# Graph attention on one core: edge lists spread with a ScalarE sign matrix and halved differences instead of a VectorE 0/1 matrix

## The chip, the core and the metric

One core of a Trainium2 chip runs the whole program. Engines are called PE (TensorE matmul), PEld (its weight loads), DVE (VectorE), ACT (ScalarE), POOL (GpSimd) and SP (SyncE, which here only issues DMAs). The metric is the device time of one execution in microseconds (us), lower is better.

## The reference

`x` is 8192 x 128 and `adj` is an 8192 x 8192 matrix of zeros and ones in float32 (256 MB), with about five ones in each column (density 0.00049, plus the diagonal). Four heads of 32 features.

```python
h = jnp.maximum(_layernorm(x, axis=-1), 0.0)
h_prime = (h @ weight.T).reshape(n, heads, f_out)
alpha_src = jnp.sum(h_prime * att_src, axis=-1)
alpha_dst = jnp.sum(h_prime * att_dst, axis=-1)
C = alpha_src[None, :, :] + alpha_dst[:, None, :]
adj_t = adj.T[..., None]
tau = adj_t * jnp.exp(jnp.maximum(0.2 * C, C))
att_weights = tau / jnp.sum(tau, axis=1, keepdims=True)
z = jnp.einsum('mnh,nhf->mhf', adj_t * att_weights, h_prime)
return x + z.reshape(n, heads * f_out) + bias
```

## The kernel before

The work has three parts. A first part (to about 60 us) makes the node table: layer norm, projection, `alpha_src` and `h_prime` rows written to DRAM as `node_table`. The main part reads all of `adj` once, finds the few ones, and gathers only the rows they name. A dense fallback runs only when a flag says that some list did not fit; with these inputs it does not run.

**The stream.** `adj` is cut into 8 bands of 1024 columns (targets), each band into 16 chunks of 2 MB. SP issues the 128 loads into `ring`, four buffers. Two conditions stand before load n: chunk n-4 has been packed by PE (its buffer is free) and chunk n-2 has landed (two in flight, line 345). In the last band the chunks are cut by columns instead (`LAST = (4, 2, 1, 1)`: eight chunks for the first four 128-column tiles, four for the next two, two each for the last two), so that the first tiles are complete early; their pieces in DRAM are 2048, 1024 and 512 bytes long.

**Packing.** For each chunk PE multiplies by powers of two (L473, `ps_codes`), which turns 16 rows of ones and zeros into one number. ACT copies them to `codes` (L633, L645 in the last bands): 512 codes for each target.

**A pair** is two tiles of 128 targets; there are 32, four to a band, numbered 0 to 31 here. For each pair DVE does:

- `find_codes` and `decode` (L840 to L921): the non-zero codes and, from their bits, a list of up to 16 sources for each target in `lists`; `degree` counts them.
- PE `offsets` (L497): one small matmul with the matrix `before`, which gives each target the number of edges of the targets ahead of it (its first edge, `C_OFF`).
- DVE `list_edges` (L928 to L944): copies the offset and `alpha_dst` into the row, and makes `of_target`, a 128 x 768 matrix with a 1 where edge e belongs to target t: one is_ge (L941) and one is_lt times the first (L944) for each of the two tiles.
- PE `spread` (L506): `of_target` transposed times the row (list, offset, `alpha_dst`, a one-hot of the target: 149 columns) in six matmuls a tile, so that each edge has its target's row in `ps_edge`. ACT `keep_edges` (L671) copies it to `edge_rows`.
- DVE `pick_sources` (L958 to L974): the edge's own source out of the list, to `src_idx`. POOL `gather` (L421): 12 indirect DMAs, 128 rows each, from `node_table`.
- DVE `logits`, ACT `exponentials` (L677), DVE `weigh` (L996, L1000), PE `sum_edges` (L521) to `ps_sum`, DVE `finish` (L1012 to L1025), ACT `store` (L686).

**Order.** The order on each engine is written out by hand as software pipelining. In the slot of pair q, DVE does find and decode of q, pick of q-1, finish of q-3, logits and weigh of q-2, list of q. PE does, between the four packs of the next band (three in band 6, and in band 7 all that are left in its first slot): offsets of q after the first, `sum_edges` of q-2 after the second, and the two `spread` of q after the last. ACT copies the codes of each pack, does store of q-3 and exponentials of q-2 after the second, and `keep_edges` of q at the end. Pair 31 is done in two halves of one tile, and its gathers are two sets of six.

`finish` of q waits until the store of q-1 has landed, since `z_out` has one buffer. The pair's exponentials feed `weigh`, which DVE can't start earlier.

## Time and profile before

| what | value |
|---|---|
| time, median of 3 runs | 912.21 us (911.34 to 914.24) |
| the profiled execution's own time | 907.84 us |
| its span, first to last instruction | 906.2 us |
| DVE, PE, POOL, ACT busy, share of the span | 72%, 53%, 52%, 14% |
| `adj` stream lands from about 20 us to | 809 us |
| behind the last landing of the stream | 97 us |

The profiled execution was 4.4 us below the median of the runs; 1.64 us of its time lie outside its span. The shares are averages over the two stages with different limits: the stream up to 809 us, and the work behind it.

### The profile page before, as it was taken

The page shows a single profiled execution, that of the slowest core. Times are in us where ns is not written, and L with a number is a line of the kernel's source. Part 1 is how long each engine was busy: PE and PEld are TensorE (multiplying, and loading weights), DVE is VectorE, ACT ScalarE, POOL GpSimd, SP SyncE. Part 2 cuts the span into 40 slices and gives each one's busy share as a digit, 9 for nine tenths or more (in the row PEclk, how much of TensorE's full clock was granted, in tenths as well). Part 3 has the DMA queues.
Part 4 walks back from the last instruction along what each step waited for, and adds up shares of the span by engine and source line. Part 5 has one row for each costly group of instructions (what it writes and reads, how often), then busy time and mean ns, then how long its engine had stood idle before and what let it go on. Part 6 is the DMA issues. An engine that isn't in the chain of part 4 may idle for free.

```text
span 906.2 us, 17736 instructions
## 1 busy us (share of the span) xinstructions
PE 479.6 (53%) x5897; PEld 455.0 (50%) x5897; DVE 655.7 (72%) x2282; ACT 129.6 (14%) x278; POOL 474.6 (52%) x420
## 2 busy tenths in 40 slices
PE   0555524564556656666666456656555545543344
PEld 0454414464556656655556455645555445543344
DVE  5622168686887688768885888678776888878883
ACT  1222101111111111111111111111111111101100
POOL 0343302754665466665555466536654666555574
PEclk9977555676775575556666677657777777768767
DMA  8999999999999999999999999999999999851111
GB/s 238 410 398 400 392 405 405 392 398 398 393 388 389 394 383 393 386 368 382 389 380 384 392 395 390 382 366 381 386 382 372 372 350 303 217 139 38 41 44 36
DMA packets 118230, 304.71 MB, mean 336 GB/s; under 512 B 10471, under 2 KB 44295, under 8 KB 118144
## 3 DMA queue, kind: packets, MB, share of 16 engines
q1 hardware_dynamic: 95856, 273.31, 80.6%
q0 software_dynamic: 13568, 26.08, 9.1%
q10 hardware_dynamic: 8720, 4.20, 1.6%
q8 instruction: 51, 0.84, 0.4%
q14 instruction: 35, 0.29, 0.1%
HBM read 299.25 MB, written 8.52 MB: 340 GB/s over the span
## 4 chain that ended last, share of the span: by engine, by line
DMA 77%; DVE 7%; issue 7%; POOL 5%; SPq 2%; PE 1%; ACT 0%; POOLq 0%; DVEq 0%; ACTq 0%
DMA ring<-in_adj 75%; POOL gathered L421 5%; DMA gathered<-node_table,src_idx 2%; SPq L328 1%; DVE of_target L944 1%; DVE codes_left L846 1%; DVE top_at L844 1%; PE ps_edge L506 1%; DVE top_at L855 1%; DVE top_code L840 0%; DVE top_code L851 0%; SPq L358 0%; DVE of_target L941 0%; SPq L330 0%; PE ps_edge L521 0%
## 5 line engine op out<-in xcount | busy, mean ns | idle before, releaser
L421 POOL DMA_INDIRECT gathered<-node_table,src_idx x384 | 441.5, 1150 | 342.0 <-DVE src_idx L974 195.1
L521 PE MATMUL ps_sum<-gathered,edge_rows 128*128 128x132 f32 x744 | 161.2, 408 | 131.8 <-DVE gathered L1000 131.8
L521 PEld LDWEIGHTS ps_sum<-gathered,edge_rows 128*128 128x128 f32 x744 | 154.1, 313 | 134.8 <-DVE gathered L1000 134.8
L473 PE MATMUL ps_codes<-pack_w,ring 128*128 128x8 bf16 x4096 | 124.1, 167 | 136.3 <-DMA ring<-in_adj 134.2
L473 PEld LDWEIGHTS ps_codes<-pack_w,ring 128*128 128x128 bf16 x4096 | 123.1, 101 | 145.0 <-issue 116.7
L506 PE MATMUL ps_edge<-lists,of_target 128*128 128x149 f32 x768 | 155.0, 369 | 37.9 <-ACT edge_rows L671 34.5
L506 PEld LDWEIGHTS ps_edge<-lists,of_target 128*128 128x128 f32 x768 | 138.5, 249 | 46.5 <-issue 43.0
L633 ACT COPY codes<-ps_codes 128x256 f32<-128x256 f32 x112 | 42.0, 375 | 363.7 <-PE ps_codes L473 354.0
L671 ACT COPY edge_rows<-ps_edge 128x894 f32<-128x894 f32 x64 | 57.9, 905 | 173.9 <-PE ps_edge L506 173.9
L840 DVE MAX8 top_code<-codes 128x8 f32<-128x512 f32 x64 | 41.3, 686 | 48.2 <-ACT codes L633 44.1
L944 DVE SCALAR_TENSOR_TENSOR of_target<-edge_no_sb,edge_end,of_target 128x768 f32<-128x768 uint16 x64 | 65.2, 1018 | 2.3
L1000 DVE TENSOR_TENSOR gathered<-gathered 128x1536 f32<-128x1536 f32 (+1 forms) x33 | 56.5, 1711 | 1.1
L497 PE MATMUL ps_misc<-degree,const_sb 128*128 128x2 f32 (+1 forms) x66 | 15.7, 307 | 74.5 <-DVE degree L916 74.5
L497 PEld LDWEIGHTS ps_misc<-degree,const_sb 128*128 128x128 f32 x66 | 13.2, 249 | 76.9 <-DVE degree L916 76.9
L851 DVE MAX8 top_code<-codes_left 128x8 f32<-128x512 f32 x64 | 41.3, 686 | 4.9 <-DVE codes_left L846 2.6
L855 DVE FIND_INDEX8 top_at<-top_code,codes_left 128x8 uint32<-128x512 f32 x64 | 43.1, 685 | 0.0
L844 DVE FIND_INDEX8 top_at<-top_code,codes 128x8 uint32<-128x512 f32 x64 | 43.1, 684 | 0.0
L846 DVE MATCH_REPLACE8 codes_left<-top_code,codes 128x512 f32<-128x512 f32 x64 | 42.8, 675 | 0.0
L941 DVE TENSOR_SCALAR of_target<-edge_no_sb,lists 128x768 f32<-128x768 uint16 x64 | 39.6, 618 | 1.1
L406 POOL TENSOR_TENSOR x_all<-x_all,edge_rows 128x512 f32 x16 | 20.5, 1280 | 28.7 <-DVE of_target L798 28.3
L265 DVE COPY gathered<-ps_edge 128x264 f32<-128x264 f32 x12 | 5.2, 433 | 36.4 <-PE ps_edge L462 36.4
L996 DVE TENSOR_TENSOR gathered<-tau,most_tau 128x48 f32<-128x48 f32 (+1 forms) x33 | 7.0, 211 | 33.3 <-ACT tau L677 33.3
(115 smaller groups left out, 464.8 us busy)
## 6 DMA issues: line engine op xcount, KB each, us to landing
ring<-in_adj SPq DMA_DIRECT2D x128, 2048.0 KB, 11.3
gathered<-node_table,src_idx POOLq DMA_INDIRECT x384, 2.6
out<-z_out ACTq DMA_DIRECT2D x31, 128.0 KB, 7.7
node_table<-gathered POOLq DMA_DIRECT2D x12, 264.0 KB, 7.1
node_table<-codes_left POOLq DMA_DIRECT2D x2, 264.0 KB, 6.8
node_table<-edge_rows POOLq DMA_DIRECT2D x2, 264.0 KB, 7.3
lists<-in_eye SPq DMA_DIRECT2D x4, 64.0 KB, 3.5
edge_no_sb<-in_edges SPq DMA_DIRECT2D x1, 192.0 KB, 4.4
```

Source lines behind the costliest of these rows:

```text
L421: pool.indirect_dma_start(gathered[:, u, b, 0:ROW], None, table[:, :], bass.IndirectOffsetOnAxis(src_idx[:, u, b:b + 1], 0), bounds_check= ...
L473: last = pe.matmul(ps_codes[:, stage, at_code:at_code + GPT], halves[:, t, b, :, 1], pack_w[:, :], start=True, stop=True)
L506: last = pe.matmul(ps_edge[:, e // 3, (e % 3) * LW:(e % 3 + 1) * LW], of_target[:, b, e * P:(e + 1) * P], lists[:, u, b, :], start=True, s ...
L521: last = pe.matmul(sums[:, b * VAL:(b + 1) * VAL], edge_rows[:, u, block, C_HOT:LW], gathered[:, u, block, HEADS:], start=(e == 0), stop=( ...
L633: nc.scalar.copy(codes[:, buffer, :, c * CT * GPT:(c + 1) * CT * GPT], ps_codes[:, c % STAGES, 0:STAGED].rearrange("p (b n) -> p b n", b=WIDE)
L671: nc.scalar.copy(edge_rows[:, u, b * BLOCKS:(b + 1) * BLOCKS, :].rearrange("p (k b) c -> p k b c", k=2), edge_view(ps_edge)).then_inc(S["e ...
L840: st.mark(v.max(first[b], codes_of[b]))
L844: st.mark(v.max_index(top_at[:, b, 0:TOP], first[b], codes_of[b]))
L846: last = v.match_replace(codes_left[:, b, :], first[b], codes_of[b], 0.0)
L855: st.mark(v.max_index(top_at[:, b, TOP:SLOTS], second[b], codes_left[:, b, :]))
L944: v.scalar_tensor_tensor(of_target[:, b, :], edge_no, edge_end[:, b:b + 1], of_target[:, b, :], ALU.is_lt, ALU.mult).then_inc(S["of_target ...
L1000: v.tensor_tensor(rows, rows, weight_of.unsqueeze(3).to_broadcast([P, count, HEADS, FO]), ALU.mult).then_inc(S["weighted"], 1)
```

## The change

`of_target` is now made by ACT: the sign of (edge number + 0.5 - offset of target t), which is +1 for all targets whose edges begin at or before e, and -1 for the others. A matrix of signs times the plain rows would give a mixture; so the rows that it multiplies, `row_steps`, hold half of the difference between each target's row and the next one's (the last row's takes the first one's sum instead), and the signed sum of these is the row of the edge's own target. PE makes the differences from `lists`, `degree` and `alpha_dst` in five matmuls a pair (`steps`) in place of one (`offsets`); ACT copies 23 columns a tile to `row_steps` (`keep_steps`) and then does two Sign activations. The one-hot part of `row_steps` is constant and is loaded once. `list_edges` is gone; two of its small maxima (`over_lists`, `over_edges`) stay on DVE, in `decode` and `pick_sources`.

The order changes with it. DVE does logits of q-2 ahead of finish of q-3. PE does `spread` of tile 0, `sum_edges` of q-2 and `spread` of tile 1 all after the slot's second pack, ahead of the third. ACT does keep_steps of q and exponentials of q-2 after the first pack, and keep_edges of q, then store of q-3, after the second. At the start `edge_no` (192 KB) is no longer loaded, but `consts` grows from 158 to 1182 columns (79 KB to 591 KB) and four `hot_steps` of 64 KB stand in place of three `eye`. The lists of instructions hold three ACT table loads before and three now, all ahead of the pairs or at the first exponential.

```diff
@@ sync, at the start
-            sp.dma_start(edge_no, edges).then_inc(S["consts_in"], 16)
...
-                    if (u, b) != (0, 0):
-                        sp.dma_start(lists[:, u, b, C_HOT:LW], eye).then_inc(S["consts_in"], 16)
+                    sp.dma_start(row_steps[:, u, b, STEPS:], hot_steps).then_inc(S["consts_in"], 16)
@@ tensor
-            def offsets(at, part=None):
+            def steps(at, part=None):
...
                 pe.wait_ge(S["degree_ready"], q + (1 + n))
-                pe.wait_ge(S["lists_done"], q + (1 + n))
-                pe.matmul(ps_misc[:, tiles], before, degree[:, tiles], start=True, stop=True
+                if not isinstance(q, int) or q + n >= 1:
+                    pe.wait_ge(S["steps_kept"], q + n)
...
+                pe.matmul(found[:, tiles, 0], minus_before, degree[:, u, tiles], start=True, stop=True)
+                pe.matmul(found[:, tiles, 1], ones, degree[:, u, tiles], start=True, stop=True)
+                pe.matmul(found[:, tiles, ROW_AT + C_OFF], offset_step, degree[:, u, tiles], start=True, stop=True)
+                pe.matmul(found[:, tiles, ROW_AT + C_DST:STEPS], row_step, dst, start=True, stop=True)
+                pe.matmul(found[:, tiles, ROW_AT:ROW_AT + SLOTS], row_step, lists[:, u, tiles, :], start=True, stop=True
                           ).then_inc(S["offset_done"], 1)
...
-                                     of_target[:, b, e * P:(e + 1) * P], lists[:, u, b, :], start=True, stop=True)
+                                     of_target[:, b, e * P:(e + 1) * P], row_steps[:, u, b, ROW_AT:], start=True, stop=True)
...
                     if c == 0:
-                        offsets(at)
-                    if c == 1 and (s is None or s >= 2):
-                        sum_edges(lagged(at, 2))
-                for b in range(PAIR):
-                    spread(at, b)
+                        steps(at)
+                    if c == 1:
+                        spread(at, 0)
+                        if s is None or s >= 2:
+                            sum_edges(lagged(at, 2))
+                        spread(at, 1)
@@ scalar
+            def keep_steps(at, part=None):
...
+                act.wait_ge(S["offset_done"], q + (1 + n))
+                if not isinstance(q, int) or q >= 2:
+                    act.wait_ge(S["edges_spread"], 2 * q - 2)
+                nc.scalar.copy(row_steps[:, u, tiles, 0:STEPS],
+                               ps_misc[:, 0:PAIR * STEPS].rearrange("p (b c) -> p b c", c=STEPS)[:, tiles, :]
+                               ).then_inc(S["steps_kept"], 1)
+                act.wait_ge(S["steps_kept"], q + (1 + n))
+                if not isinstance(q, int) or q >= 1:
+                    act.wait_ge(S["edges_spread"], 2 * q)
+                for b in range(tiles.start, tiles.stop):
+                    nc.scalar.activation(of_target[:, b, :], edge_mid, ACT.Sign, bias=row_steps[:, u, b, 0:1]
+                                         ).then_inc(S["of_target_ready"], 1)
...
+                    if c == 0:
+                        keep_steps(at)
+                        if s is None or s >= 2:
+                            exponentials(lagged(at, 2))
                     if c == 1:
+                        for b in range(PAIR):
+                            keep_edges(at, b)
                         if s is None or s >= 3:
                             store(lagged(at, 3))
-                        if s is None or s >= 2:
-                            exponentials(lagged(at, 2))
-                keep_edges(at)
@@ vector
-            def list_edges(at, part=None):
...
-                v.tensor_copy(lists[:, u, tiles, C_OFF], ps_misc[:, tiles])
-                v.tensor_tensor(edge_end[:, tiles], ps_misc[:, tiles], degree[:, tiles], ALU.add
-                                ).then_inc(S["lists_done"], 1)
...
-                for b in both:
-                    v.tensor_scalar(of_target[:, b, :], edge_no, lists[:, u, b, C_OFF:C_OFF + 1], None, ALU.is_ge
-                                    ).then_inc(S["first_found"], 1)
...
-                    v.scalar_tensor_tensor(of_target[:, b, :], edge_no, edge_end[:, b:b + 1], of_target[:, b, :],
-                                           ALU.is_lt, ALU.mult).then_inc(S["of_target_ready"], 1)
...
+                if s is None or s >= 2:
+                    logits(lagged(at, 2))
                 if s is None or s >= 3:
                     finish(lagged(at, 3))
                 if s is None or s >= 2:
-                    logits(lagged(at, 2))
                     weigh(lagged(at, 2))
-                list_edges(at)
@@ host: the constants
+    before = (p[:, None] < p[None, :]).astype(np.float32)
+    row_step = 0.5 * (eye - np.roll(eye, 1, axis=1))
+    row_step[P - 1, 0] = 0.5
+    consts[:, slice(*cols["minus_before"])] = -before
+    consts[:, slice(*cols["offset_step"])] = before @ row_step
```

On PE, the slots of pairs 28 and 29 (the first two of the last band), before: L473 is a pack, L497 `offsets`, L521 `sum_edges`, L506 `spread` of both tiles.

```order
L473 MATMUL ps_codes<-pack_w,ring 128x8 x32
L497 MATMUL ps_misc<-degree,const_sb 128x2
L473 MATMUL ps_codes<-pack_w,ring 128x8 x32
L521 MATMUL ps_sum<-gathered,edge_rows 128x132 x12
L473 MATMUL ps_codes<-pack_w,ring 128x8 x64
L506 MATMUL ps_edge<-lists,of_target 128x149 x12
L497 MATMUL ps_misc<-degree,const_sb 128x2
L521 MATMUL ps_sum<-gathered,edge_rows 128x132 x12
L506 MATMUL ps_edge<-lists,of_target 128x149 x12
```

The same place now: L474 is a pack, L501 to L505 `steps`, L514 `spread`, L529 `sum_edges`; the slot of pair 28 and the first of pair 29.

```order
L474 MATMUL ps_codes<-pack_w,ring 128x8 x32
L514 MATMUL ps_edge<-row_steps,of_target 128x149 x6
L529 MATMUL ps_sum<-gathered,edge_rows 128x132 x12
L514 MATMUL ps_edge<-row_steps,of_target 128x149 x6
L474 MATMUL ps_codes<-pack_w,ring 128x8 x64
L501 MATMUL ps_misc<-degree,const_sb 128x2
L502 MATMUL ps_misc<-degree,ones 128x2
L503 MATMUL ps_misc<-degree,const_sb 128x2
L504 MATMUL ps_misc<-alpha_dst,const_sb 128x2x4
L505 MATMUL ps_misc<-lists,const_sb 128x2x16
L514 MATMUL ps_edge<-row_steps,of_target 128x149 x6
L529 MATMUL ps_sum<-gathered,edge_rows 128x132 x12
```

The last two packs of the program (x64) stood ahead of both spreads of pair 28, and now stand behind them, and ahead of the matmuls that pair 29's signs wait for.

On ACT, the end of pair 28's slot and the slots of pairs 29 and 30, before: L645 copies codes, L671 is `keep_edges`, L686 `store`, L677 the exponentials.

```order
L645 COPY codes<-ps_codes 128x256 x2
L671 COPY edge_rows<-ps_edge 128x894 x2
L686 DMA out<-z_out 128x2x128
L677 ACTIVATE tau<-logit 128x48
L671 COPY edge_rows<-ps_edge 128x894 x2
L686 DMA out<-z_out 128x2x128
L677 ACTIVATE tau<-logit 128x48
L671 COPY edge_rows<-ps_edge 128x894 x2
```

The same place now: L655 copies codes, L681 and L688 are `keep_steps`, L702 the exponentials, L696 `keep_edges`, L711 `store`.

```order
L655 COPY codes<-ps_codes 128x256 x2
L681 COPY row_steps<-ps_misc 128x2x23
L688 ACTIVATE of_target<-const_sb,row_steps 128x768 x2
L702 ACTIVATE tau<-logit 128x48
L696 COPY edge_rows<-ps_edge 128x894 x2
L711 DMA out<-z_out 128x2x128
L681 COPY row_steps<-ps_misc 128x2x23
L688 ACTIVATE of_target<-const_sb,row_steps 128x768 x2
L702 ACTIVATE tau<-logit 128x48
L696 COPY edge_rows<-ps_edge 128x894 x2
L711 DMA out<-z_out 128x2x128
```

The exponentials of a slot now stand behind its signs, and its store behind both copies of the spread edges.

## Rows read from the trace of the kernel before

**Rows 1.** The page: span, DMA busy tenths in 40 slices, stream loads

```profile
span 906.2 us, 17736 instructions
...
DMA  8999999999999999999999999999999999851111
...
ring<-in_adj SPq DMA_DIRECT2D x128, 2048.0 KB, 11.3
```

**Rows 2.** Waits of SP's queue: who, for whom, us in total, times, longest

```profile
SPq L358 <- DMA ring<-in_adj: 507.9, 98, 7.3
...
SPq L358 <- PE ps_codes L473: 1.1, 1, 1.1
```

**Rows 3.** Chain that ended last, around 809 us: start, length, what

```profile
787.14 21.86 DMA ring<-in_adj
...
810.13 3.20 PE ps_edge L506 x12
...
817.18 0.19 DVE place L958
```

**Rows 4.** DVE in order of time, slot of pair 30 and behind: start, length

```profile
826.85 1.29 DVE L840 MAX8 top_code<-codes 128x8 f32<-128x512 f32 x2 [0.17 <-DVE of_target L944]
...
837.85 0.19 DVE L916 TENSOR_REDUCE degree<-is_src 128x2 f32<-128x32 f32 x1
...
839.91 0.17 DVE L974 SCALAR_TENSOR_TENSOR src_idx<-src_next,no_edge 128x12 uint32<-128x12 f32 x1
...
842.42 1.76 DVE L1000 TENSOR_TENSOR gathered<-gathered 128x1536 f32<-128x1536 f32 x1
...
847.99 0.69 DVE L840 MAX8 top_code<-codes 128x8 f32<-128x512 f32 x1 [0.17 <-DVE of_target L944]
...
858.93 0.21 DVE L984 TENSOR_TENSOR logit<-gathered,edge_rows 128x48 f32<-128x48 f32 x1 [1.88 <-DMA gathered<-node_table,src_idx]
...
860.89 0.17 DVE L974 SCALAR_TENSOR_TENSOR src_idx<-src_next,no_edge 128x12 uint32<-128x12 f32 x1
```

**Rows 5.** Groups of instructions by form: busy us, mean ns | idle before

```profile
L944 DVE SCALAR_TENSOR_TENSOR of_target<-edge_no_sb,edge_end,of_target 128x768 f32<-128x768 uint16 x64 | 65.2, 1018 | 2.3
L671 ACT COPY edge_rows<-ps_edge 128x894 f32<-128x894 f32 x64 | 57.9, 905 | 173.9 <-PE ps_edge L506 173.9
...
L941 DVE TENSOR_SCALAR of_target<-edge_no_sb,lists 128x768 f32<-128x768 uint16 x64 | 39.6, 618 | 1.1
...
L677 ACT ACTIVATE tau<-logit 128x48 f32<-128x48 f32 x31 | 7.5, 243 | 51.3 <-DVE logit L987 49.1 <-issue 1.9
...
L653 ACT ACTIVATE edge_rows<-ps_misc 128x512 f32<-128x512 f32 x8 | 5.0, 626 | 0.0
```

**Rows 6.** PE in order of time around the last pack, and one `sum_edges`

```profile
809.13 0.99 PE L473 MATMUL ps_codes<-pack_w,ring 128*128 128x8 bf16 x32 [7.80 <-DMA ring<-in_adj]
809.98 3.33 PE L506 MATMUL ps_edge<-lists,of_target 128*128 128x149 f32 x12
...
844.23 4.48 PE L521 MATMUL ps_sum<-gathered,edge_rows 128*128 128x132 f32 x24 [5.55 <-DVE gathered L1000]
```

**Rows 7.** Busy time by stretch: PE, PEld, DVE, ACT, POOL, then granted PE clock

```profile
810.00:813.30 3.30, 3.30 (x17) 2.95 (x14) 0.93 (x7) 0.37 (x1) 0.00 (x0) 0.51 0.01 2
814.40:816.20 1.80, 1.75 (x14) 1.78 (x14) 0.00 (x0) 0.00 (x0) 0.00 (x0) 1.00 0.00 0
```

**Rows 8.** POOL in order of time: first and last gather issue behind pair 30's indices

```profile
861.96 2.00 POOL L421 DMA_INDIRECT gathered<-node_table,src_idx  x1 [4.19 <-DVE src_idx L974]
...
894.53 1.00 POOL L421 DMA_INDIRECT gathered<-node_table,src_idx  x1 [0.30 <-issue]
```

**Rows 9.** Stores of line 686, issue to landing: whole run, and from 800 us

```profile
DMA to landing us min/median/max: 1.6/7.7/12.3
...
DMA to landing us min/median/max: 1.6/1.9/3.4
```

**Rows 10.** ACT in order of time: the square root at the start

```profile
25.63 0.26 ACT L625 ACTIVATE edge_rows<-edge_rows 128x64 f32<-128x64 f32 x1 [17.36 <-DVE edge_rows L777]
```

More of the change, by code:

```diff
@@ L68, in const_layout @@
 def const_layout(n_codes):
-    widths = [("before", P), ("slot", SLOTS), ("edge_of", BLOCKS), ("pack", GPT)]
+    widths = [("minus_before", P), ("offset_step", P), ("row_step", P), ("edge", EDGES), ("slot", SLOTS), ("edge_of", BLOCKS), ("pack", GPT)]
     at, cols = 0, {}
@@ L75, in const_layout, with gat_kernel @@
     return cols, at
-def gat_kernel(nc, x, adj, weight, att_src, att_dst, bias, eye, consts, edges, masks, out, force_dense=False):
+def gat_kernel(nc, x, adj, weight, att_src, att_dst, bias, eye, consts, hot_steps, masks, out, force_dense=False):
     N, F = x.shape
@@ L566, in _ @@
                 pack_last(done, done + 1)
-                offsets(at)
+                steps(at)
                 pack_last(done + 1, done + 2)
+                spread(at, 0)
                 sum_edges(lagged(at, 2))
+                spread(at, 1)
                 pack_last(done + 2, done + more)
-                for b in range(PAIR):
-                    spread(at, b)
             here = [Pair(BANDS - 1, (BANDS - 1) % 2, pair) for pair in range(BP)]
@@ L1074, in _ @@
             weigh(lagged(last, 2))
-            list_edges(last, 0)
             steps = find_codes(last, 1)
@@ L1078, in _ @@
             pick_sources(last, 0)
-            list_edges(last, 1)
             finish(lagged(last, 2))
@@ L1140 @@
     eye = np.eye(P, dtype=np.float32)
[L1141 to L1142 removed]
+    before = (p[:, None] < p[None, :]).astype(np.float32)
[3 more added lines that the diff above has]
+    consts[:, slice(*cols["offset_step"])] = before @ row_step
+    consts[:, slice(*cols["row_step"])] = row_step
+    consts[:, slice(*cols["edge"])] = np.arange(EDGES) + 0.5
     consts[:, slice(*cols["slot"])] = np.arange(SLOTS)
```

113 lines of the change are left out of this document (58 added, 55 removed).

## The prediction, written before the changed kernel had run

> **What bounds the kernel now.** First the page [rows 1]: the DMA engines are busy nine tenths or more in nearly every slice until about 790 us of the 906.2 us span, and one or two tenths behind that. So there are two stages, and DVE's 72% says little of either. Next, what SP's queue waits for before it issues a load of the stream [rows 2]: 98 times, 507.9 us in all, for an earlier load to land, that is 5.2 us each, and once, 1.1 us, for PE. The condition on PE stands ahead of the one on the landing, so 5.2 us is also the mean time by which packs were done before they were needed. The stream runs at the pace of its transfers; work taken off DVE there has nothing to give back.
>
> The last chunk lands at 787.14 + 21.86 = 809.0 us [rows 3], 97 us before the end. The chain shows what hangs on it: PE packs, and only then spreads pair 28, which DVE had waited for at L958 (817.18). From there DVE's slots follow one another; the slot of pair 30 starts at 826.85 [rows 4]. Pair 30's own indices come at 860.89. POOL then waits no more for DVE: it had waited 4.19 us for them and issues 24 gathers from 861.96 to 895.53 [rows 8]. So the end is the time of pair 30's indices + (906.2 - 860.9) = + 45.3 us, and the question is how much earlier these indices come.
>
> **DVE's part.** `list_edges` runs from the end of L1000 at 844.18 to 847.99 [rows 4], 3.8 us a pair; its two is_ge and two is_lt are 2 x (0.618 + 1.018) = 3.3 us of that [rows 5]. Two small maxima stay, about 0.15 us. Over 32 pairs 117 us leave DVE. In 28 of them the stream hides this: worth nothing. Of the last four each is worth up to 3.65 us, if nothing else is late.
>
> **The order of PE in pair 28's slot.** Before, both spreads stood behind the last pack; now they stand ahead of the last two. Pair 28's edges no longer wait for 809.0. But pair 29's `steps` do: they stand behind that pack, and the exponentials of pair 27 stand behind pair 29's signs on ACT, and `weigh` of 27 behind these on DVE. So the slot of pair 30 starts after this new chain, from the last landing:
> - pack: starts 809.13, 0.99 us [rows 6], to 810.1.
> - `steps`: five matmuls, each recorded as two. A spread's 12 records took 3.33 us here [rows 6] at a granted clock of 0.51, the 1.2 GHz level, and 1.76 us just behind at 1.00, 2.4 GHz [rows 7]: 0.28 or 0.147 us each. PE will have waited for the chunk as before, so I take the low level: 10 x 0.28 = 2.8 us, to 812.9. The other end is 1.5 us.
> - the copy of 2 x 23 columns: no such row; the small activation of 48 columns takes 0.24 [rows 5]. With the hand-overs 0.35, to 813.25.
> - two signs of 768 columns: no such row. ACT's 512 columns take 0.626, its 894 columns 0.905 [rows 5]; on the line between them 0.81. Two: 1.6, to 814.85; the ends are 1.25 and 1.8. The slope is for reads from PSUM, the sign reads SBUF.
> - exponentials 0.24 [rows 5] and a hand-over, to 815.15; `weigh` 0.21 + 1.76 and gaps, 2.05, to 817.2 (L1000 in [rows 4]); pair 30's `find_codes` 0.17 behind: 817.4.
>
> The row shows what ACT takes per column; the Trainium skill has a figure for just this form. ScalarE: Activation LUTs, What ACT_TABLE_LOAD costs, states about 280 ns + 0.833 ns per column for an activation with a bias per partition, which would be 0.92 us for 768 columns; the sum would end 0.2 us later. The same page's Rules for kernel authors speak against the change: relu, max, add and mul belong on VectorE, not ScalarE. For this operation the rows say otherwise: a tile's matrix took VectorE 0.618 + 1.018 = 1.64 us in two passes, and one ScalarE pass comes out at 0.81. No row here shows a Sign.
>
> Pair 30's slot thus starts at 817.4 instead of 826.85, 9.4 us earlier. What DVE must have done by then (decode of 29, pick of 28) needs no late chunk: I reckon it done near 803, since the slot of pair 29 began at 799.5 before and loses a `list_edges` in each of the slots ahead of it.
>
> **From there to pair 30's indices.** Find and decode of 30 and pick of 29: 839.91 - 826.85 = 13.1, plus 0.15: 830.6. Pair 29's gather and its landing, to L984: 858.93 - 839.91 = 19.0 (DVE waited 1.88 for it): 849.6. Pick of 30: 860.89 - 858.93 = 2.0: 851.6. Here the last `list_edges` (of pair 30) is hidden by the gather, so it gives nothing.
>
> What is late next: `store` of pair 27 now stands on ACT behind both copies of pair 30's edges, and `finish` of 28 waits for its landing, with the decode of 31's first tile queued behind it on DVE. Pair 30's degree is ready at 817.4 + 11.2 = 828.6 [rows 4]; steps 2.8, copy and signs 1.9, exponentials 0.3: 833.6; `weigh` to 835.6; `sum_edges` 4.5 to 5 [rows 6]: 840.6; the second spread 1.8 and its copy 0.9: 843.3; the store 0.4 and 1.6 to 1.9 to land, as it did behind 800 us [rows 9]: 845.4. Then 1.0 for the rest of `finish`, and 3.7 for the decode: 850.1, against 849.6 for the gather. So this costs about 0.4 (0.5 with rounding), and pair 30's indices come at 852.0, 8.9 us earlier. Were the landing the 7.7 us of the run's median, it would cost 5.8 more.
>
> **The start.** 591 - 79 - 192 + 64 = 384 KB more come on SP's queue ahead of the stream. The stream moves 2048 KB in (809 - 20) / 128 = 6.2 us (two in flight, 11.3 from issue to landing [rows 1] is near twice that), so 384 KB are 1.2 us. But the first pack hangs on the layer norm, whose square root starts at 25.63, when DVE's statistics are ready [rows 10]; the constants should have landed by then. Chunk 4 waits for that pack, so part of the 1.2 is absorbed: I take 0.5, with 0 and 1.5 as ends.
>
> **Sum.** 8.9 - 0.5 = 8.4 us off the span: 906.2 - 8.4 = 897.8; with 1.64 outside it 899.4 for the execution profiled. That execution lay 4.4 below the median of the runs, and the median is what is compared: 912.2 - 8.4 = **903.8 us**. Its own range: steps 1.3 less, signs 0.35 less or 0.2 more, start 0.5 less or 1.0 more, last landing 1 us earlier or 2 later, and 1 us of the runs' own spread: 900.5 to 908.
>
> **Rivals.**
> - Packs too late (slower). In every slot of the stream, `spread` of tile 1 (1.8 us at full clock, up to 3.3) now stands between `sum_edges` and the third pack, and `weigh` may come 0.8 later, since the exponentials stand behind copy and signs (4.9 after the degree, while pick, logits and finish take 4.2). So the third pack is 2.6 to 4.1 later than before. The mean margin is 5.2 [rows 2], so it should be hidden; the gather of the second slot of a band makes that margin smaller. It decides from the point where lateness passes the margin. One us beyond it in each of 24 looped slots would be 903.8 + 24 = 928; in one slot of four 910. Chance 0.10 for slower, 0.06 for about 910.
> - The store's landing stays near 7.7 us in the tail: 903.8 + 5.8 = 909.6. Against it: nothing but gathers and stores runs there, and all its landings behind 800 were at most 3.4 [rows 9]. Chance 0.04.
> - Something else sets pair 27's `weigh`: its gather. Pair 27's indices come about 786, its twelve gathers take 17, and the landing, beside narrow stream pieces, was up to 9 us for one pair: 812, near to 815.15. If DVE is also one slot later than I reckon, the tail gains 4 instead of 9: 908.5. Chance 0.10.
> - All of DVE's cut counts in the tail, because steps and signs are quick and the last landing comes earlier: 3.65 for each of four pairs is 14.6, so 898. The gather of pair 29 speaks against it. Chance 0.08.
> - The sign matrix doesn't give exact lists and the dense fallback starts: it reads `adj` again, which took 789 us in the stream, so over 1690 us. The halves of whole numbers are exact in float32. Chance 0.01.
>
> The forecast has 0.61. A measurement of this kernel can tell about 0.3%, 2.7 us, from no change. Faster by more (below 909.5): 0.61, 0.08, 0.10, and half of 0.04: 0.81, of which I give 0.02 back for what I overlooked: 0.79. Within 0.3%: 0.11. Slower: 0.10. The range 899 to 911 leaves out the slow case and part of the fast one.
>
> **What would show it.** Right: no `of_target` rows on DVE and signs of 0.8 us on ACT; SP waiting for PE no more than some us in all; the last landing at 808 to 811; between it and pair 30's find the chain pack, steps, copy, signs, exponentials, weigh, in 8.4 us; pair 30's indices near 852; POOL without a wait of over a microsecond behind them; 45 us from there to the end. Wrong: waits of SP's queue for packs in the loop, or a last landing later than 812 (the slow rival); DVE waiting in `finish` for a store, or at pair 27's `logits` for its gather.

## The result, and the profile after

The changed kernel took 901.17 us (median of 4 runs, 900.05 to 903.04) against 912.35 for the kernel before (4 runs): a ratio of 0.9877, 95% interval 0.9854 to 0.9901. That is 11.2 us less, where 8.4 had been forecast (903.8), inside the forecast's range of 900.5 to 908. Its profiled execution took 901.52 us with a span of 899.9 us, so this one lies on its median, where the profiled execution of before lay 4.4 us under its own.

The page of the changed kernel: span, then DMA busy tenths, the stream's loads, and the group of the signs (busy us, mean ns | idle before).

```profile
span 899.9 us, 18028 instructions
...
DMA  8999999999999999999999999999999999882121
...
L688 ACT ACTIVATE of_target<-const_sb,row_steps 128x768 f32<-128x768 f32 x64 | 56.4, 927 | 1.2 <-ACT row_steps L681 0.2
...
ring<-in_adj SPq DMA_DIRECT2D x128, 2048.0 KB, 11.8
```

The DMA line reads as in [rows 1]: the same stream with the same work behind it. VectorE is busy 61% of the span and no longer 72%; a Sign takes 0.927 us.

What SP's queue waits for now (columns as in [rows 2]):

```profile
SPq L359 <- DMA ring<-in_adj: 485.3, 97, 8.3
...
SPq L310 <- PE ps_codes L474: 26.8, 9, 5.3
```

The wait for landings is still 5.0 us a time (485.3 / 97), but nine waits for packs, 26.8 us in all, have come in. Before, the same line (the loop's wait for packs) had two:

```profile
SPq L307 <- PE ps_codes L473: 3.4, 2, 2.1
```

With the two small lines beside it, SP waited for packs 8.9 us in five waits before and 30.4 us in twelve now.

The chain that ended last, from the last two landings on (start, length, what):

```profile
789.76 24.94 DMA ring<-in_adj
814.70 0.14 issue
814.84 0.99 PE ps_codes L474 x32
815.83 0.42 PE ps_misc L501 x2
...
817.54 0.48 PE ps_misc L505 x2
818.05 0.21 ACT row_steps L681
818.28 1.76 ACT of_target L688 x2
820.04 0.14 ACT tau L702
820.20 0.22 DVE gathered L1014
...
822.12 1.29 DVE top_code L881 x2
```

This answers to [rows 3]. Where before a spread of pair 28 and its copy hung on the last landing, now it is the pack, five small matmuls, a copy, two signs, the exponentials of pair 27 and its `weigh`; the slot of pair 30 starts at 822.12, 7.4 us behind the landing at 814.70. Before it was 826.85 - 809.0 = 17.9 us behind [rows 3, 4].

VectorE in order of time, the last slot (start, length, and in brackets what it waited for), and POOL's first issue for pair 30 and the last of all:

```profile
849.23 0.42 DVE L1036 TENSOR_TENSOR z_out<-ps_sum,rden 128x256 f32<-128x256 f32 x1 [4.51 <-DMA out<-z_out]
...
853.72 0.20 DVE L1002 TENSOR_TENSOR logit<-gathered,edge_rows 128x48 f32<-128x48 f32 x1
855.74 0.17 DVE L992 SCALAR_TENSOR_TENSOR src_idx<-src_next,no_edge 128x12 uint32<-128x12 f32 x1
```

```profile
856.81 0.99 POOL L422 DMA_INDIRECT gathered<-node_table,src_idx  x1 [4.34 <-DVE src_idx L992]
...
888.27 1.00 POOL L422 DMA_INDIRECT gathered<-node_table,src_idx  x1 [0.31 <-issue]
```

VectorE waits 4.51 us in `finish` of pair 28 for pair 27's store (in the chain that ended last: `847.24 1.97 DMA out<-z_out`), and then finds pair 29's gather landed, with no wait before L1002. Pair 30's indices come at 855.74, and the end is 899.9 - 855.74 = 44.2 us behind them, against 45.3 before.

### The profile page after: what moved, and what is told of

Same layout as the page of the kernel before. It is cut to its first block, busy times and chain, and to the rows that moved or that the text cites. A ratio compares the mean times of both kernels' runs of the same rounds, so it can differ in the third digit from the quotient of the medians.

```text
span 899.9 us, 18028 instructions
## 1 busy us (share of the span) xinstructions
PE 506.9 (56%) x6161; PEld 484.0 (54%) x6161; DVE 544.9 (61%) x2055; ACT 188.2 (21%) x375; POOL 443.6 (49%) x420
## 4 chain that ended last, share of the span: by engine, by line
DMA 88%; issue 3%; SPq 2%; DVE 2%; PE 2%; POOL 2%; ACT 0%; POOLq 0%; DVEq 0%; ACTq 0%
DMA ring<-in_adj 87%; POOL gathered L422 2%; SPq L331 1%; PE ps_edge L514 1%; PE ps_sum L529 0%; SPq L359 0%; SPq L333 0%; PE ps_edge L529 0%; ACT of_target L688 0%; DMA gathered<-node_table,src_idx 0%; SPq L339 0%; DMA out<-z_out 0%; DVE top_at L896 0%; DVE top_at L885 0%; DVE codes_left L887 0%
## 5 line engine op out<-in xcount | busy, mean ns | idle before, releaser
L422 POOL DMA_INDIRECT gathered<-node_table,src_idx x384 | 410.4, 1069 | 366.3 <-DVE src_idx L992 223.8
L474 PE MATMUL ps_codes<-pack_w,ring 128*128 128x8 bf16 x4096 | 122.5, 167 | 208.9 <-DMA ring<-in_adj 202.2
L474 PEld LDWEIGHTS ps_codes<-pack_w,ring 128*128 128x128 bf16 x4096 | 119.3, 101 | 217.7 <-issue 156.1
L514 PE MATMUL ps_edge<-row_steps,of_target 128*128 128x149 f32 x768 | 165.5, 386 | 44.5 <-ACT edge_rows L696 34.9
L514 PEld LDWEIGHTS ps_edge<-row_steps,of_target 128*128 128x128 f32 x768 | 148.4, 265 | 51.3 <-issue 40.4
L529 PE MATMUL ps_sum<-gathered,edge_rows 128*128 128x132 f32 x744 | 117.7, 329 | 18.7 <-DVE gathered L1018 18.7
L529 PEld LDWEIGHTS ps_sum<-gathered,edge_rows 128*128 128x128 f32 x744 | 115.9, 244 | 21.7 <-DVE gathered L1018 21.6
L696 ACT COPY edge_rows<-ps_edge 128x894 f32<-128x894 f32 x64 | 57.9, 904 | 260.3 <-PE ps_sum L529 188.9
L501 PE MATMUL ps_misc<-degree,const_sb 128*128 128x2 f32 (+1 forms) x66 | 18.0, 342 | 75.4 <-DVE degree L957 75.4
L501 PEld LDWEIGHTS ps_misc<-degree,const_sb 128*128 128x128 f32 x66 | 15.4, 290 | 77.5 <-DVE degree L957 77.5
L688 ACT ACTIVATE of_target<-const_sb,row_steps 128x768 f32<-128x768 f32 x64 | 56.4, 927 | 1.2 <-ACT row_steps L681 0.2
L1002 DVE TENSOR_TENSOR logit<-gathered,edge_rows 128x48 f32<-128x48 f32 (+1 forms) x33 | 6.8, 206 | 66.9 <-DMA gathered<-node_table,src_idx 66.9
L681 ACT COPY row_steps<-ps_misc 128x46 f32<-128x46 f32 (+1 forms) x33 | 6.5, 197 | 135.0 <-PE ps_misc L505 135.0
```

What stands on the lines that cost most here:

```text
L422: pool.indirect_dma_start(gathered[:, u, b, 0:ROW], None, table[:, :], bass.IndirectOffsetOnAxis(src_idx[:, u, b:b + 1], 0), bounds_check= ...
L474: last = pe.matmul(ps_codes[:, stage, at_code:at_code + GPT], halves[:, t, b, :, 1], pack_w[:, :], start=True, stop=True)
L514: last = pe.matmul(ps_edge[:, e // 3, (e % 3) * LW:(e % 3 + 1) * LW], of_target[:, b, e * P:(e + 1) * P], row_steps[:, u, b, ROW_AT:], sta ...
L529: last = pe.matmul(sums[:, b * VAL:(b + 1) * VAL], edge_rows[:, u, block, C_HOT:LW], gathered[:, u, block, HEADS:], start=(e == 0), stop=( ...
L688: nc.scalar.activation(of_target[:, b, :], edge_mid, ACT.Sign, bias=row_steps[:, u, b, 0:1]).then_inc(S["of_target_ready"], 1)
L696: nc.scalar.copy(edge_rows[:, u, b * BLOCKS:(b + 1) * BLOCKS, :].rearrange("p (k b) c -> p k b c", k=2), edge_view(ps_edge)).then_inc(S["e ...
```

## Experiments

Each ratio is to the kernel before, run beside it on the same chip. The runs fell into three batches, in which before took 913.5, 908.2 and 910.4 us (the first two batches on the same chip), so the ratios are compared, not the times. The changed kernel was measured twice: 0.9877 and 0.9858. A single move is worth little more than the distance between these two, so where one is judged, the length of its tail, from the last landing to the end of the span, is given too. Landings, slots and waits are from the profile of each run.

### The kernel before once more

No edit.

> The kernel before once more, unchanged, for a second profile. Theory (its first profiled execution was a lucky one, 4.4 us below its median, and what varies is when the stream ends): the last landing falls between 809 and 815 us, and from there to the end it is 97 us again, give or take 1. Rival (the work behind the stream varies): the last landing at 809 again and more than 99 us behind it. Time 1.000 of the kernel before either way.

Measured: 1.0002 (0.9987 to 1.0017), span 910.9. The chain:

```profile
789.41 24.01 DMA ring<-in_adj
```

The last landing is at 813.4 and the end 97.5 us behind it. So in these two profiles the work behind the stream is steady (97.2 and 97.5), and what differs is the end of the stream, which came early in the first. Beside this second one the changed kernel's last landing, 814.7, is 1.3 us later, and its tail of 85.2 us is 12.3 shorter: 11.0 us together, near the 11.2 of the medians. The tail is the part that repeats: a second profile of the changed kernel (below) has its last landing at 809.7 and a tail of 85.6.

### Only the order around the last packs, with VectorE's matrix

```diff
                 sum_edges(lagged(at, 2))
+                for b in range(PAIR):
+                    spread(at, b)
                 if first:
                     pack_last(LEFT + 2, CHUNKS)
-                for b in range(PAIR):
-                    spread(at, b)
...
                 exponentials(lagged(at, 2))
+                keep_edges(at)
                 if at.pair == 0:
                     keep_last_codes(LEFT + 2, CHUNKS)
-                keep_edges(at)
```

> The kernel before, with VectorE's 0/1 matrix, and only pair 28's two spreads and the copies of their edges moved ahead of the last two packs, on PE and ACT (the slot of one pair out of 32). Theory (the order in that slot is a cause by itself): VectorE's wait of 6.15 us for pair 28's edges goes, the slot of pair 30 starts 6.2 us earlier after the last landing, time about 906.2, ratio 0.993. Rival (only the 3.65 us a pair that leave VectorE count): no change, ratio 1.000.

Measured: 905.33 us, 0.9909 (0.9879 to 0.9939). VectorE in order of time, the start of `pick_sources` of pair 28: first in the unchanged kernel's second profile,

```profile
821.61 0.18 DVE L958 TENSOR_TENSOR place<-const_sb,edge_rows 128x12 f32<-128x12 f32 x1 [8.05 <-ACT edge_rows L671]
...
831.28 1.29 DVE L840 MAX8 top_code<-codes 128x8 f32<-128x512 f32 x2 [0.17 <-DVE of_target L944]
```

then with the two lines moved:

```profile
813.73 0.18 DVE L958 TENSOR_TENSOR place<-const_sb,edge_rows 128x12 f32<-128x12 f32 x1
...
823.40 0.70 DVE L840 MAX8 top_code<-codes 128x8 f32<-128x512 f32 x1 [0.17 <-DVE of_target L944]
```

The wait for pair 28's edges, 8.05 us here, is gone, and the slot of pair 30 starts 7.9 us earlier. The last pack, at 813.15, no longer stands ahead of anything VectorE waits for in that slot. One slot's order, with nothing taken off VectorE, gives 8.1 us (0.9909; its interval allows 5.6 to 11), where the change gives 11.2; the rival (no change) is out.

What binds now is VectorE itself. The chain that ended last no longer touches the last landing: it runs through the slots of pairs 28 and 29 on VectorE, where no wait is over 0.5 us, with `list_edges` in them:

```profile
819.93 0.54 DVE of_target L941
820.50 1.03 DVE of_target L944
```

So the 3.65 us a pair that the change takes off VectorE lie on the path here, once the order has been moved.

### The changed kernel with that order put back

```diff
                 if first:
-                    pack_last(LEFT + 1, LEFT + 2)
+                    pack_last(LEFT + 1, CHUNKS)
                 spread(at, 0)
                 sum_edges(lagged(at, 2))
                 spread(at, 1)
-                if first:
-                    pack_last(LEFT + 2, CHUNKS)
...
                 if at.pair == 0:
-                    keep_last_codes(LEFT + 1, LEFT + 2)
+                    keep_last_codes(LEFT + 1, CHUNKS)
                 for b in range(PAIR):
                     keep_edges(at, b)
                 store(lagged(at, 3))
-                if at.pair == 0:
-                    keep_last_codes(LEFT + 2, CHUNKS)
```

> The changed kernel with pair 28's two spreads put back behind the last two packs, nothing else. Theory (the gain hangs on that order, and the new chain of steps, signs and exponentials is longer than what it replaced once pair 28 stands in front of it): both spreads, a sum_edges of 3 to 5 us and a copy stand ahead of pair 29's steps, so the slot of pair 30 starts 8 to 11 us later than in the changed kernel; time about 911, ratio to before 0.998. Rival (what counts is the work taken off VectorE): time at most 3 us above the changed kernel's 901.2.

This is not quite the order of the kernel before: there `sum_edges` stood ahead of the last two packs, and here it stands behind them, between the two spreads.

Measured: 911.05 us, 0.9969 (0.9950 to 0.9989). The chain that ended last:

```profile
787.93 24.77 DMA ring<-in_adj
...
812.83 1.00 PE ps_codes L474 x32
813.83 3.19 PE ps_edge L514 x12
817.02 3.75 PE ps_sum L529 x24
...
821.84 1.77 PE ps_edge L514 x12
...
823.69 0.91 ACT edge_rows L694
```

and VectorE behind it:

```profile
824.63 0.16 DVE L968 TENSOR_TENSOR over_edges<-over_edges,row_steps 128x2 f32<-128x2 f32 x1 [23.72 <-ACT edge_rows L694]
```

VectorE idles 23.7 us for pair 28's edges, and the slot of pair 30 starts 829.96 - 812.70 = 17.3 us behind the landing, 9.8 more than in the changed kernel. The 3.65 us a pair that leave VectorE are spent waiting: with this order the sign matrix keeps 0.3% of the 1.2%. That is too low for the arithmetic alone, since the 3.75 us of `sum_edges` stand in this chain and not in that of the kernel before; without them the loss would be some 3.75 us, or 0.4%, smaller (an estimate from that row). The tail is 911.4 - 812.7 = 98.7 us in this profile, whose execution took 2 us more than the median: it shows none of the 0.3%.

### Signs made twice

```diff
+                if isinstance(q, int) and q >= PAIRS - 3:
+                    for b in range(tiles.start, tiles.stop):
+                        nc.scalar.activation(spare_signs[:, 2 * (q - PAIRS + 3) + b, :], edge_mid, ACT.Sign, bias=row_steps[:, u, b, 0:1])
                 for b in range(tiles.start, tiles.stop):
                     nc.scalar.activation(of_target[:, b, :], edge_mid, ACT.Sign, bias=row_steps[:, u, b, 0:1]
```

> The changed kernel with two more Sign activations of the same size, to a spare tile, ahead of the signs of pairs 29, 30 and 31 (1.8 us a pair more on ACT). Theory (the chain behind the last landing runs through the signs of pair 29, and again through those of pair 30 by the store that finish waits for): 1.8 to 3.6 us more than the changed kernel, so 903 to 904.8, ratio to before 0.990 to 0.992. Rival (ACT is 79% idle, signs are off the path): under 0.5 us more.

Measured: 903.97 us, 0.9891 (0.9864 to 0.9918). The chain:

```profile
818.69 0.21 ACT row_steps L682
818.90 0.02 issue
818.92 1.76 ACT spare_signs L690 x2
820.68 1.65 ACT of_target L692 x2
822.33 0.14 ACT tau L706
```

The extra signs stand in the chain behind the last landing at their full length, and `weigh` of 27 behind them. By the medians the loss is 1.3 us against the changed kernel's first measurement (0.9877) and 3.0 against its second (0.9858, below); the intervals overlap, so in time it is only consistent with the theory, and the trace decides. The slot of pair 30 starts 9.1 us behind the last landing and no longer 7.4, pair 30's indices come 44.3 us behind it and no longer 41.0 (41.5 in the second profile), and the tail is 88.0 us, against 85.2 and 85.6 in the two profiles of the changed kernel. Signs are on the path there, though ACT idles four fifths of the span.

### The last pack behind the slot of pair 29

```diff
                 spread(at, 1)
                 if first:
-                    pack_last(LEFT + 2, CHUNKS)
+                    pack_last(LEFT + 2, CHUNKS - 1)
+                if at.pair == 1:
+                    pack_last(CHUNKS - 1, CHUNKS)
...
                 if at.pair == 0:
-                    keep_last_codes(LEFT + 2, CHUNKS)
+                    keep_last_codes(LEFT + 2, CHUNKS - 1)
+                if at.pair == 1:
+                    keep_last_codes(CHUNKS - 1, CHUNKS)
```

> The changed kernel with the very last pack (and its copy) moved behind the slot of pair 29 on PE and ACT: pair 29's steps no longer stand behind the last landing. Theory (that landing starts the chain): pair 27's weigh is then bound by its gather and the store of pair 25, which were done at 807.6 and 810 us, so the slot of pair 30 starts near 813.5 and not 822, and the end follows: 8 us less than the changed kernel, 892 to 894. Rival (the gathers or VectorE bind just behind): 2 us less at most.

Measured: 893.64 us, 0.9835 (0.9811 to 0.9860), beside 908.15 for before: by the ratio 3.8 us less than the changed kernel's first measurement and 2.1 less than its second, whose interval overlaps; not 8. That 893.64 lies within the 892 to 894 expected is luck: the kernel before took 4 us less in this batch too. The chain of the last landing is cut, but in this profile VectorE was late one slot ahead of it:

```profile
794.63 0.42 DVE L1040 TENSOR_TENSOR z_out<-ps_sum,rden 128x256 f32<-128x256 f32 x1 [7.06 <-DMA out<-z_out]
```

`finish` of pair 25 waited 7.06 us for the store of pair 24, which ACT had issued only at 782.27, behind both copies of edges, and which landed some 12 us later, with the stream's last chunks in flight. My figure had taken the slot of pair 29 to start as in the changed kernel. But the edit does not reach this wait: everything that it moves comes later, and the same store was issued at 778.09 in the changed kernel's profile and VectorE did not wait for it. It belongs to this execution (895.6 us; the four took 891.8, 892.0, 895.3 and 895.6). A second part lies behind it: from pair 29's indices (827.49) to pair 30's (849.83) it took 22.3 us, and 20.4 in the changed kernel. How much of the missing 4 to 6 us each accounts for stays open.

### The store ahead of the copies

```diff
+                store(lagged(at, 3))
                 for b in range(PAIR):
                     keep_edges(at, b)
-                store(lagged(at, 3))
                 if at.pair == 0:
                     keep_last_codes(LEFT + 2, CHUNKS)
```

> The changed kernel with the store of a slot put ahead of its two copies of edges on ACT, in the slots of pairs 28 to 30 only. The wait of 4.5 us in finish of pair 28 for pair 27's store goes in both theories. Theory (a tie: pair 29's gather landed at 853.6, when VectorE got to its logits at 853.7): VectorE waits for the gather instead, gain 0 to 0.7 us. Rival (the store's wait is on the path by itself): 3.5 to 4.5 us less than the changed kernel's 901.2.

Measured: 895.65 us, 0.9876 (0.9844 to 0.9908): no gain that can be told from noise, and a tail of 86.6 us. VectorE, last slot:

```profile
846.30 0.21 DVE L1002 TENSOR_TENSOR logit<-gathered,edge_rows 128x48 f32<-128x48 f32 x1 [4.39 <-DMA gathered<-node_table,src_idx]
848.34 0.17 DVE L992 SCALAR_TENSOR_TENSOR src_idx<-src_next,no_edge 128x12 uint32<-128x12 f32 x1
```

The 4.51 us for the store became 4.39 us for the gather. It was the tie that the prediction had worked out (850.1 against 849.6), and the rival, that the store's wait counts by itself (3.5 us or more, a ratio of 0.984 at most), is out.

### The pick of pair 30 first

```diff
-            finish(lagged(last, 3))
             decode(last, steps, 0)
-            logits(lagged(last, 2))
             pick_sources(lagged(last, 1))
+            finish(lagged(last, 3))
+            logits(lagged(last, 2))
             weigh(lagged(last, 2))
```

> The changed kernel with pick_sources of pair 30 put ahead of finish of 28 and logits of 29 on VectorE in the last slot, behind the decode of pair 31's first tile. Theory (the end hangs on POOL's unbroken 24 gathers behind pair 30's indices): the indices come near 850 instead of 856, POOL starts on them as soon as pair 29's twelve are issued (852.5 instead of 856.8), 4 us less: 897. Rival (pair 31's indices, which come later on VectorE, bind then): no gain.

Measured: 893.21 us, 0.9840 (0.9823 to 0.9857), by the ratio 3.4 us less than the changed kernel's first measurement and 1.6 less than its second. The intervals overlap, and again the trace decides: the tail is 889.4 - 806.7 = 82.7 us, 2.5 to 2.9 shorter. POOL around its first issue for pair 30, the second row:

```profile
843.48 1.00 POOL L422 DMA_INDIRECT gathered<-node_table,src_idx  x1 [0.30 <-issue]
844.78 1.00 POOL L422 DMA_INDIRECT gathered<-node_table,src_idx  x1 [0.30 <-issue]
```

Here POOL's 4.34 us without indices are gone: it issues pair 30's twelve straight behind pair 29's, and pair 31's behind them. That the end hangs on POOL's last 24 gathers holds; the rival (pair 31's indices bind) would have left a wait there.

### The old order in the stream

```diff
                 for c in range(PER_PAIR):
                     pack(at.band + 1, at.pair * PER_PAIR + c)
                     if c == 0:
                         steps(at)
-                    if c == 1:
-                        spread(at, 0)
-                        if s is None or s >= 2:
-                            sum_edges(lagged(at, 2))
-                        spread(at, 1)
+                    if c == 1 and (s is None or s >= 2):
+                        sum_edges(lagged(at, 2))
+                for b in range(PAIR):
+                    spread(at, b)
```

and the same for the slots of band 6, with ACT's copies and store to match.

> The changed kernel with the order of the kernel before in the stream (spreads behind the slot's last pack, their copies and the store as before on ACT, up to pair 27) and the new order only in the last band. Theory (the margin of the packs hid the new order, though SP's queue waited 26.8 us for packs instead of 3.4): time within 1.5 us of the changed kernel, the last landing at most 1 us earlier. Rival (the new order costs the stream what SP waited): the stream ends 3 us or more earlier, and the time is 3 us or more below 901.2.

Measured: 897.21 us, 0.9874 (0.9854 to 0.9893), the changed kernel's time. SP's queue:

```profile
SPq L310 <- PE ps_codes L474: 6.4, 4, 2.4
```

Its waits for packs fall from 26.8 us to 6.4, and nothing is gained: the last landing is at 809.4 and the tail 86.2 us, while two other runs of this batch, with the new order, had their last landing at 807.6 and 806.7. In 28 of 32 pairs the new order neither gains nor costs anything beyond the 0.2% of the interval.

### The changed kernel beside the last four

No edit.

> The changed kernel once more, unchanged, to stand beside the others on this chip: ratio 0.986 to 0.990.

Measured: 896.85 us against 910.37, 0.9858 (0.9835 to 0.9880). The last landing is at 809.7, the tail 85.6 us.

### Two moves, and VectorE's matrix

The edit of the second experiment, and this:

```diff
-            finish(lagged(last, 3))
             decode(last, steps, 0)
-            logits(lagged(last, 2))
             pick_sources(lagged(last, 1))
+            finish(lagged(last, 3))
+            logits(lagged(last, 2))
             weigh(lagged(last, 2))
```

> The kernel before, with VectorE's 0/1 matrix, and two moves only: pair 28's spreads ahead of the last two packs (measured alone at 0.9909), and pick_sources of pair 30 ahead of finish of 28 and logits of 29 in the last slot. Theory (the gain lies in the order behind the last landing, not in what makes the matrix): POOL starts on pair 30 about 3.8 us earlier, ratio 0.986 to 0.988, as fast as the changed kernel. Rival (without the cut on VectorE the second move finds nothing, since the slots of VectorE bind): 0.990 or more.

Measured: 899.61 us, 0.9881 (0.9862 to 0.9900), beside 0.9858 for the changed kernel. POOL goes on at pair 30 (second row) with 0.25 us more than its usual gap:

```profile
850.88 1.00 POOL L421 DMA_INDIRECT gathered<-node_table,src_idx  x1 [0.30 <-issue]
852.43 0.99 POOL L421 DMA_INDIRECT gathered<-node_table,src_idx  x1 [0.55 <-issue]
```

The kernel before comes within 0.2% of the change, with intervals that overlap, by moving lines of its last band. But this sets two moves against a changed kernel that has only one of them. Like for like, the changed kernel with the pick first has 0.9840 (0.9823 to 0.9857) and this one 0.9881 (0.9862 to 0.9900): 3.7 us, though from two batches. Without the second move it is 0.9877 and 0.9858 against 0.9909. So what is left of the change besides these two moves, the sign matrix above all, is worth about 0.3 to 0.5%, and in one thing the rival was right: from the slot of pair 29 to pair 30's indices no wait of VectorE is over 0.4 us here, so its slots do bind.

### Three moves on the changed kernel

The last pack late, the pick of pair 30 first, and the store ahead of the copies, this time in the slots of pairs 24 to 27 too:

```diff
+                store(lagged(at, 3))
                 for b in range(PAIR):
                     keep_edges(at, b)
-                store(lagged(at, 3))
                 keep_last_codes(pair * LAST_PACKS + 2, (pair + 1) * LAST_PACKS)
```

> The changed kernel with three moves: the last pack behind the slot of pair 29, the store ahead of the copies of edges in the slots of pairs 24 to 30, pick_sources of pair 30 first in the last slot. Theory (the last pack moved late gained 4 and not 8 us because VectorE waited 7 us for the store of pair 24, which this takes away): the moves add up, slot of pair 30 about 8 us and POOL's last 24 gathers about 12 us earlier than in the changed kernel, ratio 0.975 to 0.978. Rival (the gathers' landings beside the stream's narrow pieces bind): only the 3.5 us of the pick and the 4 us of the pack remain, 0.979 to 0.981.

Measured: 887.85 us, 0.9757 (0.9739 to 0.9776), the fastest kernel of the study: 9 us below the changed one beside it, 22.5 below before. VectorE's long waits at `logits`, of pairs 27 and 29:

```profile
810.14 0.21 DVE L1006 TENSOR_TENSOR logit<-gathered,edge_rows 128x48 f32<-128x48 f32 x1 [6.67 <-DMA gathered<-node_table,src_idx]
...
844.90 0.21 DVE L1006 TENSOR_TENSOR logit<-gathered,edge_rows 128x48 f32<-128x48 f32 x1 [2.97 <-DMA gathered<-node_table,src_idx]
```

No wait for a store is left in the last slots and none for the last landing; the slot of pair 30 starts at 813.74 (817.09 in the changed kernel beside it). What binds now are the gathers: POOL issues 36 in a row from 827.99, those of pair 29 included. The rival (0.979 to 0.981) is out. How much of the gain is the earlier store's in the slots of pairs 24 to 27 was not measured by itself, nor were the three moves tried with VectorE's matrix, so whether VectorE's cut counts here is not shown: with 6.67 us of waiting ahead of pair 27's `logits`, part of a longer slot would be hidden.

### The pairs' constants behind the first loads

Three moves and this (the columns of `consts` reordered to match, and PE waiting for `late_in` ahead of the first pair):

```diff
-            sp.dma_start(const_sb[:, :], consts).then_inc(S["consts_in"], 16)
+            small = cols["minus_before"][0]
+            sp.dma_start(const_sb[:, 0:small], consts[:, 0:small]).then_inc(S["consts_in"], 16)
...
             for c in range(RING):
                 load(0, c)
+            sp.dma_start(const_sb[:, small:], consts[:, small:]).then_inc(S["late_in"], 16)
+            for u in range(2):
+                for b in range(PAIR):
+                    sp.dma_start(row_steps[:, u, b, STEPS:], hot_steps).then_inc(S["late_in"], 16)
```

> The same as the run with three moves, and the constants that only the pairs need (576 KB of const_sb and four hot_steps) loaded behind the first four loads of the stream and not ahead of them. Theory (their 0.4 MB ahead of the stream shifted its landings by 1.4 us for chunk 0 and 0.75 us for chunk 4): 0.5 to 1.4 us less than the run with three moves. Rival (the first pack hangs on the layer norm, and the bytes only move): no difference.

Measured: 889.40 us, 0.9763 (0.9742 to 0.9784): no difference, though the times alone, with intervals of 2 us to each side, could not tell one of 0.5 to 1.4. The stream's first pieces of the chain, with three moves,

```profile
20.17 14.01 DMA ring<-in_adj
...
45.31 13.14 DMA ring<-in_adj
58.52 12.33 DMA ring<-in_adj
```

and with the late constants:

```profile
18.04 13.23 DMA ring<-in_adj
...
42.99 16.37 DMA ring<-in_adj
59.42 12.23 DMA ring<-in_adj
```

The stream starts 2 us earlier, loses it in the third piece, which takes 16.37 us in place of 13.14, and is 0.9 behind at 59 us. That agrees with the rival (the bytes only move), but it is one profile of each, and this point varies by as much without any edit: the changed kernel's first profile, with the constants ahead as in the three moves, has its fourth piece at 60.52 and not 58.52.

## Why the prediction was right, point by point

- **The stream hides all but the last pairs.** Right. The old order in the stream is worth nothing, and the margin of 5.2 us read from SP's waits held, though it was partly used: 26.8 us of waiting for packs appeared. The rival of late packs was right in its mechanism and wrong in its price. The reading "once, 1.1 us, for PE" was incomplete: SP had waited for packs five times, 8.9 us, on three lines of the kernel.
- **The new chain behind the last landing.** Right in every link, and the links were sized from rows: from the pack's start 8.3 us were reckoned, and 822.12 - 814.84 = 7.3 measured. The steps took 818.02 - 815.83 = 2.2 and not 2.8: the granted clock was 0.50 there, the 1.2 GHz level, as taken, but two records of a small matmul take 0.42 to 0.48, less than the 0.55 of a spread's two with 149 columns. The two signs took 1.76 and not 1.6; one takes 0.927. The line between two copies of ACT (0.81) was too short, and the figure of the Trainium skill (ScalarE: Activation LUTs, What ACT_TABLE_LOAD costs), 0.92, agrees with the trace.
- **From pair 30's slot to its indices.** 13.2 us to pair 29's (835.30), as reckoned; then 20.4 and not 21.4. The tie between the store and the gather was there, and the landing of 1.6 to 1.9 us that was taken for the store held (1.97 here).
- **The end 45.3 us behind these indices.** 44.2 measured.
- **The start.** 0.5 had been taken. Chunk 4's piece of the chain starts 1.65 us later than in the first profile of before, and 0.8 later than in the second; but the next piece starts at 60.52, and at 60.59 in that second profile. The last landing was 1.3 later than in the second in one profile of the changed kernel and 3.8 earlier in the other. So no run shows a cost of the start that reaches the end.
- **The term that was mis-sized**: the tail, 97.2 to 88.3 forecast and 85.2 measured, 3.1 us more gain, spread over steps (0.6), the rest of the chain (0.4), the gather and pick (1.0) and the end (1.1). Against it stands 0.8 more for the stream's end in this profile. 8.4 - 0.8 + 3.1 = 10.7, beside 11.2 measured.
- **Its own signs of being wrong.** All of them appeared, with the time inside the range: waits for packs in the loop, a last landing later than 812 (814.7), VectorE waiting in `finish` for a store (4.51 us), and at pair 27's `logits` for its gather (3.19 us, until 807.65). None of them was on the path, or it was there already in the sum: the packs cost nothing, the landing varies from one execution to the next, the store's wait tied with the gather, and pair 27's `weigh` had to wait until 820.20 for its exponentials anyway. The signs were drawn too tight to tell the forecast from its rivals. Pair 30's indices, expected near 852, came at 855.74 because the landing was 5.7 us later; behind the landing they were at 41.0 and not 43.0.
- **What the sum couldn't say by itself** is whose gain it is. It had put 9.4 us on the start of pair 30's slot and called that VectorE's part and the order's together. The order of one slot alone gives 0.9909; the change with that slot's packs first gives 0.9969, and both together 0.9877 and 0.9858. That 0.9909 x 0.9969 = 0.9878 is in part luck: each factor has an interval of 0.2 to 0.3% to each side, and the second has `sum_edges` in its chain, which the kernel before had not. The two causes are not independent either: behind the old order VectorE's cut is spent waiting, and once the order is moved VectorE binds and its cut counts.
- **The share of VectorE.** That all of its cut counts in the last four pairs (14.6 us, 898) had been given a small chance, with pair 29's gather against it. It did not come: the tail is 12 us shorter, most of it is the order's, and VectorE found that gather only just landed.

## What to carry to other kernels

In a streamed kernel look first for what stands behind the last transfer in each engine's queue: an in-order queue makes work that needs none of the last data wait for it. Here moving two lines in one slot out of 32 gave some 8 us, and taking 3.7 us a pair off the busiest engine gave some 3 to 5. The mean wait of the issuing queue for its landings, once the other conditions are met, served here as a margin for what delays the consumers. Where two waits tie, taking one away shows nothing; find what the end hangs on (here one engine issuing without a gap) and bring forward what starts that. When a rival kernel is built from a change's parts, give both sides the same moves before judging what is left.

## What the runs showed of the hardware

Two executions of one kernel differed in when the stream ended (809.0 and 813.4 us) and not in the work behind it (97.2 and 97.5). A store of 128 KB landed in about 2 us with the stream over; one issued at 782.27, with the stream's last chunks in flight, took some 12 us and held VectorE for 7.06. A float32 matmul of two columns took 0.42 us (two records) at the 1.2 GHz level, one of 32 columns 0.48 and one of 149 columns 0.55, so its columns hardly counted.
